# Third layer of a graph network on one core: DMA transposes in place of TensorE transposes, four PSUM places for four tiles, and a new split of the multiplying between ScalarE and VectorE

## The chip, the cores and the metric

One Trainium2 chip, one of its cores. The metric is the device time of one launch in microseconds (us); lower is better. The kernel before was timed three times: 11568.02, 11578.35 and 11596.62 us, median 11578.35 us.

## The reference, cut to what matters

Four message-passing layers run one after the other over the same graph: 12,500 nodes with 32 features, 200,000 edges sorted by their target node. Only the third layer is touched. For each edge it builds weights from the edge's own ten attributes and contracts them with the features of both end nodes:

```python
xs = concat([x[src, :8], x[dst, :8]])                  # 16 scalars per edge
xv = concat([x[src, 8:], x[dst, 8:]]).reshape(E,16,3)  # 16 vectors per edge
y1, y2 = spherical(edge_vec)                           # here: unit vectors
h = sqrt(2) * relu(emb @ W1 / sqrt(10))                # 10 -> 16 hidden, per edge
w = (h @ W2 / 4).reshape(E, 7, 16, 8)
s_out, g_out, v_out = ...                              # sums over u of x[e,u] * w[e,path,u,o]
edge_ftr = concat([tanh(s_out), tanh(g_out) * v_out]) * norm
out = segment_sum(edge_ftr, dst)
```

## The kernel before, in words

**Tiling.** The edges are padded to 128 x 1568: partition p holds the 1568 edges in a row, cut into NCH = 28 chunks of JC = 56 columns. A chunk has NG = 14 groups of G = 4 columns, and a column is a tile of 128 edges. Two groups together are one of NV = 7 split units (V = 8 columns). Chunks alternate between two buffers `b` of `zin`; `steps` writes the first two and last two chunks out and loops over the rest. So the layer has 28 x 14 = 392 groups and 1568 tiles.

**Idea of the layer.** The product of hidden values h[k] and features z[u] is not formed before the matrix multiplication. TensorE multiplies each tile's transposed features with the weight table `wz`, which gives 48 outputs x 16 hidden in PSUM (`y`, two halves of 384 columns, and 16 more columns that are the hidden layer). Then each of the 768 numbers of an edge is multiplied with the hidden value of its k and summed over k.

**One tile, in order.** The features are f32 and are multiplied in bf16 parts. ScalarE copies the high part (`split_high`, into `parts`, which the profile calls `ea`, line 605), GpSimd subtracts (`split_rest`, line 577), ScalarE copies the middle part (`split_mid`, line 605), GpSimd subtracts again (`split_low`, line 584). One such split serves two groups. TensorE transposes a group with 12 transposes (line 923) into banks 0 and 1, ScalarE copies them to `tz` in two instructions (line 605). TensorE runs `columns`: for each tile four matmuls of 400 columns (line 944) and two of 384 (line 949). ScalarE makes the hidden values (`relu2`, line 754, one a tile). VectorE multiplies tiles 0, 1 and 2 of a group (`product`, line 1486), ScalarE multiplies tile 3 in 16 instructions (line 744), VectorE sums over k, two tiles at a time (`sum_pair`, line 1496).

**Places.** PSUM has eight banks. Two hold the transposed tiles, six hold `y` with three places of two banks; `place = (0, 1, 0, 2)`: tiles 0 and 2 of a group share a place.

**What else runs in the layer.** GpSimd gathers the source rows of the next chunk, 56 indirect DMAs a chunk (line 482), five ahead of each split instruction. VectorE spreads the target rows over the chunk after (`spread_part`, line 1183, steps 0 to 3), combines the chunk before (`combine2`, lines 1447 to 1458, steps 4 to 6), scans it (`segment_part`, line 1158, steps 7 and 8) and projects the next one (`project`, lines 1472 to 1480, step 11). SyncE (SP) issues the plain DMAs.

**What sets the order.** Each engine runs a list of instructions written out by hand and waits on semaphores. On TensorE and ScalarE a step s issues the transposes of group s and the matmuls and products of group s - 1. On TensorE the transposes stand between the second and the third tile.

## Time and profile before

| | |
|---|---|
| time, median of three runs | 11578.35 us |
| time of the profiled execution | 11589.63 us |
| its span | 11587.8 us |
| granted TensorE clock, mean over the span | 0.829 |
| busy, share of the span: PE, DVE, ACT, POOL | 67%, 62%, 30%, 71% |
| third layer's matmuls (line 944), first and last start | 4521.3 and 7824.8 us |

PE is TensorE's matmuls, PEld its weight loads, DVE is VectorE, ACT ScalarE, POOL GpSimd, SP SyncE. The shares of the whole span are averages over four layers with different limits, and in the third one they are other ones; so the stretch of that layer is read by itself. An instruction whose start lies before the end of the one ahead of it overlaps with it: what it costs in a row of instructions is the time from start to start. A clock of 1.00 is 2.4 GHz and 0.50 is 1.2 GHz.

### The profile page before, as it was taken

What the parts mean: (1) busy time and instruction counts of PE and PEld (TensorE: products, weight loads), DVE (VectorE), ACT (ScalarE), POOL (GpSimd) and SP (SyncE); (2) the same over time, 40 slices, a digit from 0 to 9 for tenths busy, and PEclk for the clock granted to TensorE, in tenths of its full rate; (3) what the DMA queues carried; (4) which work ended last, traced back from release to release, by engine and by line L of the source; (5) the groups of instructions that cost most, each with busy time, mean ns of one, the idle gap of its engine ahead of it and who ended that gap; (6) DMA issues with size and microseconds to landing.
All of it is one profiled execution on the core that took longest, in us unless ns stands there. A gap on an engine that the chain in (4) does not pass through costs nothing.

```text
span 11587.8 us, 134976 instructions
## 1 busy us (share of the span) xinstructions
PE 7813.8 (67%) x40912; PEld 4336.1 (37%) x40912; DVE 7190.8 (62%) x12427; ACT 3470.4 (30%) x11176; POOL 8259.0 (71%) x8210
## 2 busy tenths in 40 slices
PE   2289999528888812666666666663877775877772
PEld 2245555314444401333333333331444442444441
DVE  9622332236666643999999999994555552655553
ACT  0034433200000003777777777770000001000000
POOL 6777777577777767767767676746777775777776
PEclk9966666569999956999999999996988885988886
DMA  3135444211111111111111111101111111111111
GB/s 126 16 51 69 62 61 61 36 21 32 31 31 32 34 36 23 24 31 24 30 25 29 26 24 31 24 19 29 30 30 30 30 30 27 30 30 30 30 30 27
DMA packets 909217, 402.55 MB, mean 35 GB/s; under 512 B 752361, under 2 KB 879606, under 8 KB 908525
## 3 DMA queue, kind: packets, MB, share of 16 engines
q1 hardware_dynamic: 658730, 269.24, 10.7%
q0 software_dynamic: 250048, 128.35, 7.8%
q8 instruction: 168, 2.75, 0.1%
q14 instruction: 271, 2.22, 0.1%
HBM read 227.06 MB, written 169.99 MB: 34 GB/s over the span
## 4 chain that ended last, share of the span: by engine, by line
POOL 51%; issue 22%; DVE 15%; PE 5%; ACT 5%; DMA 1%; DVEq 1%; ACTq 0%; POOLq 0%; SPq 0%
POOL zin L482 32%; POOL ea L482 6%; ACT prod L744 4%; POOL fetched L482 4%; DVE prod L1486 3%; DVE att L1496 3%; DVE fetched L1496 3%; PE psum L944 3%; POOL spread L487 3%; POOL dst_rows L482 2%; POOL att L482 2%; POOL qtemp L482 2%; DVE zout L1158 2%; DVE zin L1183 1%; PE psum L949 1%
## 5 line engine op out<-in xcount | busy, mean ns | idle before, releaser
L482 POOL DMA_INDIRECT zin<-table,idx x5432 | 5311.0, 978 | 1695.8 <-issue 1580.6
L887 PE MATMUL psum<-zin,dst_rows 128*128 128x448 bf16 (+1 forms) x17640 | 3715.2, 368 | 1016.9 <-DVE dst_rows L1278 1013.7
L887 PEld LDWEIGHTS psum<-zin,dst_rows 128*128 128x128 bf16 x17640 | 1743.4, 100 | 2728.1 <-DVE dst_rows L1278 1073.1
L944 PE MATMUL psum<-wz,tz 128*128 128x400 bf16 x6272 | 1484.1, 364 | 1131.6 <-DVE prod L1486 1126.9
L638 ACT ACTIVATE dst_rows<-ident,rest 128x128 f32<-128x128 f32 x843 | 337.9, 401 | 4179.4 <-PE psum L878 4179.4
L744 ACT ACTIVATE prod<-psum,hid 128x48 f32<-128x48 f32 x6272 | 1262.2, 391 | 100.8 <-PE psum L949 81.2
L944 PEld LDWEIGHTS psum<-wz,tz 128*128 128x128 bf16 x6272 | 597.6, 104 | 1750.0 <-DVE prod L1486 1262.6
L1486 DVE TENSOR_TENSOR prod<-psum,hid 128x768 f32<-128x768 f32 x1176 | 1082.5, 948 | 224.1 <-ACT hid L754 188.5
L1289 DVE TENSOR_TENSOR hid<-psum,dst_rows 128x448 f32<-128x448 f32 (+1 forms) x840 | 526.3, 627 | 982.7 <-PE psum L887 982.7
L605 ACT ACTIVATE tz<-psum 128x512 bf16<-128x512 bf16 (+4 forms) x1205 | 857.3, 759 | 755.7 <-PE psum L853 411.8
L1278 DVE TENSOR_TENSOR dst_rows<-psum,part_row 128x896 bf16<-128x896 f32 x843 | 909.2, 1078 | 16.7 <-DVE carry L1324 10.0
L482 POOL DMA_INDIRECT ea<-table,src_idx x728 | 688.9, 946 | 221.9 <-issue 221.9
L1317 DVE TENSOR_TENSOR_SCAN zout<-psum,carry,zin 128x56 f32<-128x56 f32 (+1 forms) x1792 | 425.4, 312 | 659.4 <-DMA zin<-table,idx 659.4
L949 PE MATMUL psum<-wz,tz 128*128 128x384 bf16 x3136 | 833.6, 350 | 0.0
L1293 DVE TENSOR_REDUCE zin<-hid 128x32 f32<-128x448 f32 (+1 forms) x840 | 792.9, 944 | 28.8
L867 PEld LDWEIGHTS psum<-w,hid 64*128 64x128 f32 x3136 | 577.1, 274 | 474.2 <-issue 463.7
L1496 DVE TENSOR_REDUCE fetched<-prod 128x96 f32<-128x1536 f32 x392 | 683.0, 1742 | 0.6 <-ACT prod L744 0.6
L1496 DVE TENSOR_REDUCE att<-prod 128x96 f32<-128x1536 f32 x392 | 683.0, 1742 | 0.0
L860 PE MATMUL psum<-tz,w 96*64 96x512 f32 x784 | 644.5, 918 | 0.3 <-ACT tz L605 0.3
L867 PE MATMUL psum<-w,hid 64*128 64x32 f32 x3136 | 622.8, 354 | 0.0
L482 POOL DMA_INDIRECT fetched<-rows,end_idx x500 | 502.2, 1004 | 157.8 <-issue 150.8
L577 POOL TENSOR_TENSOR rest<-zin,ea 128x768 f32<-128x768 f32 x196 | 323.9, 1652 | 368.0 <-ACT ea L605 365.7
(268 smaller groups left out, 7762.3 us busy)
## 6 DMA issues: line engine op xcount, KB each, us to landing
rows<-zout SPq DMA_DIRECT2D x112, 896.0 KB, 3.9
zin<-table,idx POOLq DMA_INDIRECT x5432
rows<-zout SPq DMA_DIRECT2D x28, 952.0 KB, 3.9
spread<-ea SPq DMA_DIRECT2D x33, 784.0 KB
zin<-in_a SPq DMA_DIRECT2D x28, 896.0 KB, 10.7
zin<-spread SPq DMA_DIRECT2D x28, 896.0 KB, 16.8
dst_rows<-spread SPq DMA_DIRECT2D x28, 896.0 KB
ea<-table,src_idx POOLq DMA_INDIRECT x728
```

The costliest lines, as they stand in the source:

```text
L482: return pool.indirect_dma_start(out=dst, out_offset=None, in_=src, in_offset=bass.IndirectOffsetOnAxis(ap=index, axis=0))
L605: return act.activation(dst, src, ACT.Copy)
L744: ins = act.activation(by_hidden[0][:, :, :, k], by_hidden[1][:, :, :, k], ACT.Copy, scale=hid[:, 0, 48 + k:49 + k])
L860: pe.matmul(bank[2 + g % 2][0:64, :], w01[:, :], tz[0:ZW, g % 2, 0:512], start=True, stop=True).then_inc(sem("hidden0"), 1)
L867: ins = pe.matmul(bank[4 + g % 2][:, j * F:(j + 1) * F], hid[0:64, g % 2, j * P:(j + 1) * P], w02[:, :], start=True, stop=True)
L887: ins = pe.matmul(picked_p[odd][:, 0:n], hot_rows[odd][:, way, :], thirds(k)[third][:, way, :], start=(way == 0 and third == 0), stop=(way ...
L944: ins = pe.matmul(y[:, place[j], 1, 0:NB], rows_[1 + r], wz[q][:, NA + r * NB:NA + (r + 1) * NB], start=(r == 0 and q == 0), stop=(r == 1 ...
L949: ins = pe.matmul(y[:, place[j], 0, 0:NA], rows_[0], wz[q][:, 0:NA], start=(q == 0), stop=(q == 1))
L1278: tt(hot_rows[odd], shown_p[odd].unsqueeze(1).broadcast_to([P, WAYS, P]), part_row[:, :].unsqueeze(2).broadcast_to([P, WAYS, P]), ALU.is_equal
L1293: dve.tensor_reduce(zrow(b, table_w[k])[:, POOLED + r, 0:w], line.rearrange("p v w -> p w v"), AX.X, ALU.add).then_inc(sem(f"chosen_row{k} ...
L1486: tt(prod[:, j].rearrange("p (a o k) -> p a o k", a=2, k=16), y[:, place[j], :, 0:NA].rearrange("p a (o k) -> p a o k", k=16), hid[:, 0, 1 ...
L1496: dve.tensor_reduce(eo[b][:, G * g + 2 * q:G * g + 2 * q + 2, :].rearrange("p j w -> p (j w)"), prod[:, 2 * q:2 * q + 2].rearrange("p j (o ...
```

## The change

1. The transposes leave TensorE. SP issues one DMA transpose for each group (12 blocks of 128 x 128 bf16, from `parts` to `tz`), 392 in all, between its other DMAs. With them go the 12 transposes of TensorE and the two copies of ScalarE per group.
2. `y` takes all eight banks: four places, one for each tile of a group.
3. In odd groups ScalarE multiplies tile 2 as well as tile 3; VectorE then multiplies two tiles instead of three. `prod` has six places instead of four.
4. `relu2` handles two tiles at a time, and waits for both tiles' matmuls.
5. ScalarE's part of the split stands behind its products, and the split is made one step earlier (`next_split`: v = (s + 3) // 2); GpSimd takes four rows a step instead of five, sixteen rows ahead, and VectorE projects in step 10.

```diff
-        turned01 = bank[0].bitcast(BF16).rearrange("p (j w) -> p j w", j=G)
...
+        y = psum[:, :].rearrange("p (j a w) -> p j a w", j=4, a=2)
+        def vector_products(cc, g):
+            return 5 * NG // 2 * cc + 5 * (g // 2) + 3 * (g % 2)
+        def product_place(g, j):
...
+            def load_a10(b, c):
                 hold(sp, sem("split2"), NV * (c - 1))
-                load_idx(2, b, c)
                 sp.dma_start(zrow(b, ZW)[:, :, ZA:ZE],
                              d["a10"].rearrange("(p j) w -> p j w", j=J)[:, cols(c), :]
                              ).then_inc(sem(f"loaded2_{b}"), 16)
-                if not isinstance(i, int):
...
+            for b in range(2):
+                load_idx(2, b, b)
+                load_a10(b, b)
+            sp.wait_ge(sem("spread"), 16 * NT * 3)
+            load_dst_rows(0)
+            load_dst_rows(1)
+            def turn(i, b, c, s):
+                n = c * NG + s
+                if s % 2 == 0:
+                    hold(sp, sem("split2"), c * NV + s // 2 + 1)
+                if not (isinstance(n, int) and n < 2):
+                    hold(sp, sem("column2"), G * (n - 1))
+                blocks = 3 * G * (s % 2)
+                sp.dma_start_transpose(
+                    tz_b[:, s % 2].rearrange("p j s e -> p (j s) e"),
+                    parts[:, (b + s // 2) % 2, blocks:blocks + 3 * G].rearrange("p j k f -> p (j k f)")
+                    ).then_inc(sem(f"transposed2_{s % 2}"), 16)
+                if s == 11 and not (isinstance(c, int) and c == 0):
+                    store_rows(2, i if b else i - 1, 1 - b, c - 1)
+                if isinstance(c, int) and c >= NCH - 2:
+                    return
+                if s == 2:
+                    load_idx(2, b, c + 2)
+                if s == 12:
+                    load_a10(b, c + 2)
+                    load_dst_rows(c + 2)
+            steps(sp, turn, 0)
...
             def step2(i, b, c, s):
-                if s < -(-JC // TAKES) and not (isinstance(c, int) and c >= NCH - 1):
-                    take_rows(i if b == 0 else i + 1, 1 - b, c + 1, TAKES * s, TAKES * (s + 1))
+                if s < NG - AHEAD:
+                    if not (isinstance(c, int) and c >= NCH - 1):
+                        take_rows(i if b == 0 else i + 1, 1 - b, c + 1, TAKES * (s + AHEAD), TAKES * (s + AHEAD + 1))
+                elif not (isinstance(c, int) and c >= NCH - 2):
+                    if s == NG - AHEAD:
+                        hold(pool, sem("split_rest"), NV * (c + 1))
+                    take_rows(i + 1, b, c + 2, TAKES * (s + AHEAD - NG), TAKES * (s + AHEAD - NG + 1))
                 if nxt := next_split(b, c, s):
-                    (split_rest if s % 2 == 0 else split_low)(*nxt)
+                    (split_rest if s % 2 else split_low)(*nxt)
...
             def step2(i, b, c, s):
-                at = behind(i, b, c, s, 1)
...
+                if isinstance(c, int) and c == NCH:
+                    return
+                n = c * NG + s
+                for pair in range(2):
+                    relu2(n, s, pair)
+                act.wait_ge(sem("relu2"), 2 * n + 2)
+                after(act, sem("summed2"), 2 * n - 2)
+                if s % 2:
+                    scale_tile(s, 2)
+                scale_tile(s, 3)
+                if nxt := next_split(b, c, s):
+                    (split_high if s % 2 else split_mid)(*nxt)
+                if s == 3 and not (isinstance(c, int) and c == 0):
                     tanh2(1 - b, c - 1)
-            def relu2(at, j):
...
+            def scale_tile(g, j):
+                to, of = [t.rearrange("p a (o k) -> p a o k", k=16) for t in
+                          (prod[:, product_place(g, j)].rearrange("p (a o) -> p a o", a=2), y[:, j, :, 0:NA])]
+                for k in range(16):
+                    ins = act.activation(to[:, :, :, k], of[:, :, :, k], ACT.Copy,
+                                         scale=hid[:, g % 2, 16 * j + k:16 * j + k + 1])
+                ins.then_inc(sem("act_wide2" if j == 2 else "act_product2"), 1)
+            def relu2(n, g, pair):
+                act.wait_ge(sem("column2"), G * n + 2 * pair + 2)
+                act.activation(hid[:, g % 2, 32 * pair:32 * (pair + 1)].rearrange("p (j k) -> p j k", k=16),
+                               y[:, 2 * pair:2 * pair + 2, 1, 3 * P:NB], ACT.Relu).then_inc(sem("relu2"), 1)
...
-                at = behind(i, b, c, s, 1)
...
+                n, done = c * NG + s, vector_products(c, s)
+                pe.wait_ge(sem(f"transposed2_{s % 2}"), 16 * (NG // 2 * c + s // 2 + 1))
+                for j in range(G):
                     if j == 3:
-                        after(pe, sem("act_product2"), m)
+                        after(pe, sem("act_product2"), n)
+                    elif j == 2 and s % 2 == 0:
+                        after(pe, sem("act_wide2"), NG // 2 * c + s // 2)
                     else:
-                        after(pe, sem("product2"), 3 * m + (0, -1, 1)[j])
-                    rows_ = [tz_b[:, g % 2, j, q] for q in range(3)]
+                        after(pe, sem("product2"), done - (3 if s % 2 else 2) + j + 1)
+                    rows_ = [tz_b[:, s % 2, j, q] for q in range(3)]
                     for r in range(2):
                         for q in range(2):
-                            ins = pe.matmul(y[:, place[j], 1, 0:NB], rows_[1 + r],
...
+                            pe.matmul(y[:, j, 1, 0:NB], rows_[1 + r],
+                                      wz[q][:, NA + r * NB:NA + (r + 1) * NB],
+                                      start=(r == 0 and q == 0), stop=(r == 1 and q == 1))
                     for q in range(2):
-                        ins = pe.matmul(y[:, place[j], 0, 0:NA], rows_[0], wz[q][:, 0:NA],
+                        ins = pe.matmul(y[:, j, 0, 0:NA], rows_[0], wz[q][:, 0:NA],
                                         start=(q == 0), stop=(q == 1))
                     ins.then_inc(sem("column2"), 1)
...
-            def product(n, j):
...
+            def product(n, g, j):
+                dve.wait_ge(sem("relu2"), 2 * n + j // 2 + 1)
+                tt(prod[:, product_place(g, j)].rearrange("p (a o k) -> p a o k", a=2, k=16),
+                   y[:, j, :, 0:NA].rearrange("p a (o k) -> p a o k", k=16),
+                   hid[:, g % 2, 16 * j:16 * (j + 1)].unsqueeze(1).unsqueeze(1).broadcast_to([P, 2, 24, 16]), ALU.mult
                    ).then_inc(sem("product2"), 1)
-            def sum_pair(n, b, g, q):
-                dve.wait_ge(sem("product2"), 3 * n + 2 + q)
-                if q:
+            def sum_pair(cc, b, g, q):
+                n, done = cc * NG + g, vector_products(cc, g)
+                if q == 0:
+                    dve.wait_ge(sem("product2"), done + 2)
+                else:
+                    if g % 2:
+                        dve.wait_ge(sem("act_wide2"), NG // 2 * cc + g // 2 + 1)
+                    else:
+                        dve.wait_ge(sem("product2"), done + 3)
                     dve.wait_ge(sem("act_product2"), n + 1)
+                pair = product_place(g, 2 * q)
                 dve.tensor_reduce(eo[b][:, G * g + 2 * q:G * g + 2 * q + 2, :].rearrange("p j w -> p (j w)"),
-                                  prod[:, 2 * q:2 * q + 2].rearrange("p j (o k) -> p (j o) k", k=16),
+                                  prod[:, pair:pair + 2].rearrange("p j (o k) -> p (j o) k", k=16),
                                   AX.X, ALU.add).then_inc(sem("summed2"), 1)
             def step2(i, b, c, s):
                     _, bb, cc, g = at
                     n = cc * NG + g
                     after(dve, sem("summed2"), 2 * n - 1)
-                    product(n, 0)
+                    product(n, g, 0)
                     if not (isinstance(cc, int) and cc == 0 and g == 0):
-                        sum_pair(n - 1, bb if g else 1 - bb, (g - 1) % NG, 1)
...
+                        sum_pair(cc if g else cc - 1, bb if g else 1 - bb, (g - 1) % NG, 1)
+                    product(n, g, 1)
+                    if g % 2 == 0:
+                        product(n, g, 2)
+                    sum_pair(cc, bb, g, 0)
```

ScalarE's list, before, in the middle of a chunk (`ea` is `parts`, `hid` the hidden values; two groups):

```order
422 L754 ACTIVATE hid<-psum 128x16 [waits hidden2] x2
423 L605 ACTIVATE tz<-psum 128x4x256 [waits column2,transposed2]
424 L605 ACTIVATE tz<-psum 128x4x128
425 L754 ACTIVATE hid<-psum 128x16 [waits hidden2]
426 L605 ACTIVATE ea<-rest 128x24x32 [waits split_rest]
427 L754 ACTIVATE hid<-psum 128x16 [waits hidden2]
428 L744 ACTIVATE prod<-psum,hid 128x48 [waits column2,summed2,relu2]
429 L744 ACTIVATE prod<-psum,hid 128x48 x15
430 L754 ACTIVATE hid<-psum 128x16 [waits hidden2] x2
```

and now (an even group, an odd one, and the split's middle part of the next):

```order
306 L784 ACTIVATE hid<-psum 128x32 [waits column2] x2
307 L777 ACTIVATE prod<-psum,hid 128x48 [waits summed2,relu2]
308 L777 ACTIVATE prod<-psum,hid 128x48 x15
309 L644 ACTIVATE ea<-rest 128x24x32 [waits split_rest]
310 L784 ACTIVATE hid<-psum 128x32 [waits column2] x2
311 L777 ACTIVATE prod<-psum,hid 128x48 [waits summed2,relu2]
312 L777 ACTIVATE prod<-psum,hid 128x48 x31
313 L644 ACTIVATE ea<-zin 128x24x2x32 [waits transposed2_1,transposed2_0]
```

The copies to `tz` are gone, the split part (`ea<-rest`, `ea<-zin`) moved from the middle of a group's work to behind its products, and every second group has 32 product instructions.

TensorE's list, before, from one group's transposes to the next group's:

```order
547 L944 MATMUL psum<-wz,tz 128x400 [waits product2,transposed_copied2]
548 L944 MATMUL psum<-wz,tz 128x400 x3
549 L949 MATMUL psum<-wz,tz 128x384 x2
550 L944 MATMUL psum<-wz,tz 128x400 [waits product2]
551 L944 MATMUL psum<-wz,tz 128x400 x3
552 L949 MATMUL psum<-wz,tz 128x384 x2
553 L923 MATMUL psum<-ident_b,ea 128x128 [waits transposed_copied2]
554 L923 MATMUL psum<-ident_b,ea 128x128 x11
555 L944 MATMUL psum<-wz,tz 128x400 [waits product2]
```

and now, the last two tiles of an odd group and the first of the next even one (`transposed2_0` is the semaphore of the DMA transposes of even groups):

```order
530 L954 MATMUL psum<-wz,tz 128x400 [waits product2]
531 L954 MATMUL psum<-wz,tz 128x400 x3
532 L958 MATMUL psum<-wz,tz 128x384 x2
533 L954 MATMUL psum<-wz,tz 128x400 [waits act_product2]
534 L954 MATMUL psum<-wz,tz 128x400 x3
535 L958 MATMUL psum<-wz,tz 128x384 x2
536 L954 MATMUL psum<-wz,tz 128x400 [waits product2,transposed2_0]
```

Nothing stands between the tiles any more, and each group's first matmul waits for a DMA.

SP's list has 392 DMA transposes in it. The transpose of every even group waits for `split2`, the end of GpSimd's `split_low`, and in step 12 of a chunk two plain loads (`load_a10`, `load_dst_rows`) stand between two transposes.

## Rows read from the trace of the kernel before

**Rows 1.** Stretch; busy us of PE, PEld, DVE, ACT, POOL; clock, DMA share, GB/s

```profile
4600.00:7700.00 3100.00, 2026.38 (x13164) 1139.95 (x13164) 2906.21 (x3939) 2293.04 (x8444) 2147.34 (x1826) 0.92 0.14 27
```

**Rows 2.** Timeline of DVE, the same copy in two chunks: start us, us, instruction

```profile
6013.37 0.18 DVE L1162 COPY carry<-zout 128x32 f32<-128x32 f32 x1
...
6132.32 0.18 DVE L1162 COPY carry<-zout 128x32 f32<-128x32 f32 x1
```

**Rows 3.** Waits, 4600 to 7700: who waited for whom, us in total, times, longest

```profile
PE psum L944 <- DVE prod L1486: 1067.2, 635, 4.9
ACT hid L754 <- PE psum L944: 579.3, 436, 4.9
DVE prod L1486 <- ACT hid L754: 173.9, 118, 2.6
```

**Rows 4.** Timeline of DVE, one group without any extra work, and what follows

```profile
6039.92 0.95 DVE L1486 TENSOR_TENSOR prod<-psum,hid 128x768 f32<-128x768 f32 x1
6040.79 1.74 DVE L1496 TENSOR_REDUCE att<-prod 128x96 f32<-128x1536 f32 x1
6042.44 1.81 DVE L1486 TENSOR_TENSOR prod<-psum,hid 128x768 f32<-128x768 f32 x2
6044.17 1.74 DVE L1496 TENSOR_REDUCE att<-prod 128x96 f32<-128x1536 f32 x1
6048.51 0.96 DVE L1486 TENSOR_TENSOR prod<-psum,hid 128x768 f32<-128x768 f32 x1 [2.59 <-ACT hid L754]
```

**Rows 5.** Groups of instructions, 4600 to 7700: busy us, mean ns | idle before, releaser

```profile
L482 POOL DMA_INDIRECT zin<-table,idx x1460 | 1543.5, 1057 | 409.9 <-issue 366.9 <-ACT ea L605 16.8 <-POOL ea L584 16.4
L744 ACT ACTIVATE prod<-psum,hid 128x48 f32<-128x48 f32 x5856 | 1178.5, 391 | 95.8 <-PE psum L949 76.5 <-ACT hid L754 18.9
L605 ACT ACTIVATE tz<-psum 128x1024 bf16<-128x1024 bf16 x732 | 567.0, 847 | 114.4 <-PE psum L923 112.6
L923 PE MATMUL psum<-ident_b,ea 128*128 128x128 bf16 x4392 | 305.6, 219 | 0.0
L577 POOL TENSOR_TENSOR rest<-zin,ea 128x768 f32<-128x768 f32 x183 | 302.4, 1652 | 309.5 <-ACT ea L605 307.4
L605 ACT ACTIVATE ea<-zin 128x1536 bf16<-128x1536 f32 x183 | 271.6, 1484 | 0.0
L754 ACT ACTIVATE hid<-psum 128x16 f32<-128x16 f32 x1463 | 270.1, 242 | 594.2 <-PE psum L944 579.3 <-issue 4.4
L605 ACT ACTIVATE ea<-rest 128x768 bf16<-128x768 f32 x183 | 154.1, 842 | 0.0
```

**Rows 6.** Timeline of PE, before and after VectorE's `project` in step 11

```profile
6034.15 0.84 PE L944 MATMUL psum<-wz,tz 128*128 128x400 bf16 x4
...
6035.15 0.83 PE L923 MATMUL psum<-ident_b,ea 128*128 128x128 bf16 x12
6040.93 1.52 PE L944 MATMUL psum<-wz,tz 128*128 128x400 bf16 x4 [4.94 <-DVE prod L1486]
...
6042.88 1.54 PE L944 MATMUL psum<-wz,tz 128*128 128x400 bf16 x4
...
6046.65 0.84 PE L944 MATMUL psum<-wz,tz 128*128 128x400 bf16 x4
```

**Rows 7.** Busy time by engine in two short stretches, columns as in rows 1

```profile
6015.00:6020.00 5.00, 4.94 (x20) 2.20 (x19) 4.88 (x4) 2.81 (x13) 4.21 (x5) 0.66 0.97 370
...
6040.00:6045.00 5.00, 4.07 (x13) 1.96 (x14) 5.00 (x6) 1.85 (x3) 0.67 (x1) 0.50 0.01 0
```

**Rows 8.** DMA issues, 4600 to 7700: KB each, median us from issue to landing

```profile
rows<-zout SPq DMA_DIRECT2D x26, 896.0 KB, 4.2
...
zin<-in_a SPq DMA_DIRECT2D x26, 280.0 KB, 6.4
```

**Rows 9.** Timeline of SP, one plain load

```profile
6014.78 0.33 SPq L442 DMA_DIRECT2D dst_rows<-spread  x1
```

105 lines of the change are left out of this document (18 added, 87 removed).

## The prediction

> **What bounds the kernel now.** I read first the busy time by engine over the third layer's steady stretch, since the page's shares are means over four layers. There VectorE is busy 2906 of 3100 us, 94%; ScalarE 74%, GpSimd 69%, TensorE 65% at a mean clock of 0.92 [rows 1]. Next the period: the same copy of VectorE comes back after 118.95 us [rows 2], and the layer is 28 such chunks. So VectorE works 111.5 us of a chunk and idles 7.4. Then the waits: TensorE waits 1067 us for VectorE's products, ScalarE 579 us for TensorE, VectorE 174 us for ScalarE's hidden values [rows 3]. The reader is to see a ring in which VectorE is nearly always the late one: its 7.4 us are what the ring costs beyond VectorE's own work.
>
> What VectorE pays is taken from start to start [rows 4]: a product 0.87, two of them 1.73, so 0.865 each; a sum 1.65. A chunk has 42 products and 28 sums, 82.5 us; the other 29.0 of its 111.5 are spreading, combining, scanning and projecting, which lie in steps 0 to 8 and 11 (10 after the change).
>
> **The change part by part.** All sums are for a chunk; times 28 they go onto the profiled execution's 11589.6 us, which is 11 us above the median of the three runs, and these 11 us are taken off at the end.
>
> *VectorE.* Seven products fewer: 7 x 0.865 = 6.1 us. Its work falls to 105.5. If the 7.4 us of idling stayed, the chunk would take 112.9. That is the prize.
>
> *ScalarE.* It gains 7 x 3.22 us of products (1178.5 us over 366 groups) and loses 14 x 1.55 of copies to `tz` [rows 5], and half of its hidden-value instructions. A pair of groups costs it now 3 x 3.22 + 1.48 + 0.84 + 4 x 0.2 = 12.8 us, before 2 x 3.22 + 2 x 1.55 + 1.48 + 0.84 + 8 x 0.18 = 13.3. A seventh of the old period is 17.0. Not the bound by its sum.
>
> *TensorE.* The 12 transposes of a group, 0.83 us (305.6 over 366 groups), go: 11.7 us [rows 5]. Four tiles at 1.00 us each remain at the clock's upper level [rows 6]: 56 us of work in some 118. As it was waiting for VectorE anyway, this brings nothing directly; what it does to the clock is below.
>
> *GpSimd.* Same instructions: 56 gathers at 1.34 with their gaps, 14 subtractions at 1.65 [rows 5], together some 98 us. Beside 105.5 it is close, not first.
>
> *The DMA transpose.* The trace of before has none, so it is bounded. From below: 896 KB land 4.2 us after their issue [rows 8] and such a load runs at 370 GB/s [rows 7], 2.5 us, which leaves 1.7 fixed; the 384 KB of a group then take 1.1 + 1.7 = 2.8 us. From above: the attribute load of 7168 pieces of 40 bytes lands after 6.4 us [rows 8], so 0.66 ns a piece; 384 KB in pieces of 32 bytes (16 elements), 12,288 of them, would take 8.1 + 1.7 = 9.8 us. I take 3.8, twice the straight copy's engine time: both sides are regular and 256 bytes of a partition belong together in one block, which is nearer to the large copies. The Trainium skill's page DMA: Bandwidth & Descriptors (Latency and other measured facts) has an effective 261 GB/s for a DMA transpose with a non-contiguous middle dimension: an estimate from it is 1.5 + 1.7 = 3.2 us, and the chunk below would be 4 us shorter, about no change. No run here shows that yet.
>
> *The new ring.* The old ring had the split ahead of ScalarE's products and two groups in flight between transposes and matmuls. Now an even group's matmuls wait for this row of steps, which begins when ScalarE ends its products of the last even group: `split_mid` 0.84, `split_low` 1.65, issue 0.33 [rows 9], transpose 3.8, four tiles 4.0, hidden values 0.2, 16 product instructions 3.22, and again `split_mid`. That is 14.0 us for a pair, if nothing else is late. Behind the waiting transpose on SP stand the odd group's transpose and the plain DMAs; behind TensorE's wait all tiles of both groups; and VectorE waits for these. VectorE's load for a pair is 5 x 0.865 + 4 x 1.65 = 10.9 us plus its other work, 29.0 over six pairs, 4.8 each: 15.7, and 10.9 in the pair of steps 12 and 13. So the ring is the longer one in one pair of seven, with 1.7 us to spare in the six others.
>
> *The clock.* In this ring TensorE idles from its last odd tile (which begins when `split_mid` does) to the transpose's landing: 0.84 + 1.65 + 0.33 + 3.8 - 1.0 = 5.6 us, in every pair. Before, the idling of 4.94 us behind VectorE's projection is what the rows show such a gap to do: the tiles after it take 1.95 us instead of 1.00 (40.93 to 42.88), and only the fourth is fast again [rows 6]; the granted clock of that stretch is 0.50 [rows 7]. Three tiles took 5.72 us instead of 3.0: 2.7 more. With the transposes gone from between the tiles, TensorE is also emptier over all. I let every pair pay 2.7: a ring of 16.7 us, now above VectorE's 15.7 in all seven pairs: 7 x 16.7 = 116.9. The bounds of this term are 0 and 3.8 (all four tiles slow).
>
> *What the ring and VectorE cost each other.* TensorE's first tiles wait for VectorE's products, so the two rows of steps are not independent and the longer one is a floor. Before, this cost 7.4 us over VectorE's work. I keep half, 3.7; bounds 0 and 7.4.
>
> *Two loads ahead of a transpose.* In step 12 the attribute load (4.7 us on the queue) and the target rows (2.5) stand ahead of the transpose of group 13. It lands 11.0 us after its turn where a group lasts 8.5: up to 2.5 late, I take 1.0. The gathers' earlier start and the larger `prod` I cost at nothing: what hides them is GpSimd's 20 us of slack.
>
> *Start.* The second split's `split_low` now stands behind 20 gathers instead of 10: 10 x 1.34 = 13 us once, I take 12.
>
> Sum: 116.9 + 3.7 + 1.0 = 121.6 against 118.95, +2.65; times 28 = +74; +12 for the start; 11589.6 + 86 = 11676, and 11 off: **11,665 us**.
>
> **The rivals.** *The prize is paid (faster).* The clock holds, or the idling is shorter because `split_mid` is reached early, and VectorE's 15.7 stays the longer row: 6 x 15.7 + 14.0 + 3.7 = 111.9, -7.05 x 28 + 12 = -185: 11,393 us; without the 3.7 it is 11,290. For it: before, TensorE's clock fell mostly behind VectorE's extra work, the mean is 0.92 [rows 1], and ScalarE, GpSimd and TensorE are all under 85% of the new period. Against: the gap of 5.6 us is made of four steps in a row, none of which can overlap.
>
> *The pieces are small (much slower).* The transpose takes up to 9.8 us. The ring is then 14.0 + 6.0 + 3.8 = 23.8, the chunk 166.6, +47.7 x 28: 12,925 us; half way, at 6.8, 20.8 a pair and 145.6, +26.7 x 28: 12,340 us. From 5.5 us of transpose on even a warm ring is as long as VectorE's 15.7. For it: small pieces are the one thing that made a DMA slow here [rows 8]. Against: nothing in the rows says that a transpose writes so.
>
> *One block after the other (far slower).* If the 12 blocks of a transpose go in turn, each with the fixed 1.7 us of a load, one takes 20.4 us and the two of a pair, on one queue, 40.8: 285.6 a chunk, +166.6 x 28: 16,250 us. For it only that SP sends one instruction for 12 blocks; against it that the plain loads spread over all 16 DMA engines (share 0.97, rows 7). The Trainium skill's page VectorE: DVE Perf Modes (The three transpose paths) gives 1309 ns to a 128 x 128 bf16 transpose by DMA against 390 on TensorE; by that rule, taken in turn, a group's would be an estimate of 15.7 us, 31.4 a pair, and 220 a chunk. No run here shows it yet.
>
> *Nothing moves.* With a transpose of 3.2 us, or a clock term of 2 instead of 2.7, the chunk is within 1 us of the old one.
>
> **How the numbers follow.** Forecast, 11,620 to 11,770 us: 0.40. No change: 0.12. Faster: 0.28. Small pieces: 0.14. In turn: 0.06. Within 0.3% (35 us) is about what a measurement of this kernel can't tell from no change. Faster by more 0.28, within 0.12, slower by more 0.40 + 0.14 + 0.06 = 0.60. The range leaves out the last case, the slower half of the small pieces, and the faster end below the rival's 11,393: 11,360 to 12,400. Beside it the likeliest case's own range is 11,620 to 11,770.
>
> **What would show it.** In the profile after: 35 products and 28 sums on VectorE a chunk, busy 105 us, and idle over 12, put down to ScalarE's hidden values, which wait for TensorE; TensorE's matmuls waiting for the DMA transpose at even groups, over 4 us each, with the clock of the layer under 0.85; transposes landing 3 to 5 us after their issue; GpSimd waiting for ScalarE's parts; a period of 120 to 124 us. A transpose landing after 6 us or more gives the third case; matmuls that wait for products and not for the DMA, with a clock above 0.9, the faster one. The forecast is wrong if the chunk is under 118.

## The result, and the profile after

The changed kernel took 11837.1 us in the median of four runs (11801.19 to 11838.62); the kernel before, run beside it, 11587.49 us (11568.02 to 11608.02). The ratio is 1.0208, with a 95% interval of 1.018 to 1.0235; the medians lie 250 us apart. The kernel is clearly slower, though the interval leaves open whether by more than 2% or by less. The forecast of 11,665 us was a slowdown of 87 us against the 11578.35 us it started from. The time lies in the wide range and outside the likeliest case's own one (11,620 to 11,770).

The layer first. Stretch of the layer in the kernel after; columns as in [rows 1]:

```profile
4600.00:7900.00 3300.00, 1988.39 (x8760) 943.69 (x8760) 2914.46 (x3735) 2252.60 (x9878) 2152.23 (x1825) 0.82 0.37 68
```

VectorE, 94% busy before, is 88% busy, and the clock went from 0.92 to 0.82. The period is in the same copy as in [rows 2], 125.94 us apart here:

```profile
6007.00 0.18 DVE L1171 COPY carry<-zout 128x32 f32<-128x32 f32 x1
...
6132.94 0.18 DVE L1171 COPY carry<-zout 128x32 f32<-128x32 f32 x1
```

Over 22 chunks this copy comes every 126.65 us, and every 118.7 us before. So a chunk is 8 us longer, 223 us over 28; some 25 lie outside the steady chunks. Busy share times period gives VectorE 111.9 us of work a chunk and 14.8 of idling; before, with the period of 118.7, it was 111.3 and 7.4. Both halves need an explanation: seven products fewer took nothing off the work, and the idling doubled.

Waits of the kernel after, 4600 to 7600 us, against [rows 3]:

```profile
ACT hid L784 <- PE psum L958: 916.6, 492, 5.3
PE psum L954 <- DMA tz<-ea: 737.5, 175, 8.9
POOL rest L609 <- ACT ea L644: 542.7, 155, 8.5
PE psum L954 <- DVE prod L1494: 371.4, 249, 5.8
DVE prod L1494 <- ACT hid L784: 275.6, 94, 8.3
```

TensorE now waits more for the DMA transpose than for VectorE's products, 4.2 us a time. The transpose is not slow in itself: from issue to landing it takes a median of 4.7 us (DMA issues of the kernel after, 4600 to 7900 us):

```profile
tz<-ea SPq DMA_TRANSPOSE x366, 4.7
```

Where it stands is what hurts. This is one turn of the ring in a pair of groups with little extra work, from one `split_mid` to the next (timeline of the kernel after; start us, us, instruction, idle before and who ended it):

```profile
6175.78 0.96 ACT L644 ACTIVATE ea<-rest 128x768 bf16<-128x768 f32 x1
...
6176.92 1.65 POOL L616 TENSOR_TENSOR ea<-rest,ea 128x768 bf16<-128x768 f32 x1 [2.23 <-ACT ea L644]
...
6183.02 1.51 PE L954 MATMUL psum<-wz,tz 128*128 128x400 bf16 x4 [4.54 <-DMA tz<-ea]
...
6184.96 1.54 PE L954 MATMUL psum<-wz,tz 128*128 128x400 bf16 x4
...
6186.94 1.53 PE L954 MATMUL psum<-wz,tz 128*128 128x400 bf16 x4
6187.18 0.20 ACT L784 ACTIVATE hid<-psum 128x32 f32<-128x32 f32 x1 [0.74 <-PE psum L958]
6187.41 0.96 DVE L1494 TENSOR_TENSOR prod<-psum,hid 128x768 f32<-128x768 f32 x1 [3.45 <-ACT hid L784]
...
6189.83 0.20 ACT L784 ACTIVATE hid<-psum 128x32 f32<-128x32 f32 x1 [2.46 <-PE psum L958]
...
6190.14 3.22 ACT L777 ACTIVATE prod<-psum,hid 128x48 f32<-128x48 f32 x16
...
6193.09 0.96 ACT L644 ACTIVATE ea<-rest 128x768 bf16<-128x768 f32 x1
```

It is the row of steps of the forecast, 17.3 us long: `split_mid` to `split_low` 1.1, `split_low` 1.65, from its end to the first matmul 4.45, from there to ScalarE's products 7.1 (four tiles in 6.8 instead of 4.0), and 2.95 to the next `split_mid`. The granted clock was 0.50 in the first two tiles, 0.64 in the third and 1.00 in the fourth. VectorE's two groups have 10.9 us of products and sums, and it idles 3.45 us in it for the hidden value.

Then the work of VectorE. Groups of instructions of the kernel after, 4600 to 7600 us (busy us, mean ns, idle before):

```profile
L1494 DVE TENSOR_TENSOR prod<-psum,hid 128x768 f32<-128x768 f32 x829 | 771.4, 947 | 293.8 <-ACT hid L784 275.6 <-DVE carry L1171 5.1 <-DVE carry_in L1199 5.1
...
L1192 DVE TENSOR_TENSOR_SCAN zin<-pen,carry_in,dst_rows 128x56 f32<-128x56 f32 (+1 forms) x761 | 266.4, 421 | 0.0
L1167 DVE TENSOR_TENSOR_SCAN zout<-keep,carry,zout 128x56 f32<-128x56 f32 (+1 forms) x736 | 218.2, 371 | 0.0
...
L1489 DVE TENSOR_TENSOR zin<-zin,qtemp 128x896 f32<-128x896 f32 x24 | 48.6, 2027 | 0.8
```

In the same stretch of the kernel before, the two scans took 337 and 314 ns, and the last instruction of the projection 1092 ns. A product takes what it took, 947. Two places show what happens, both beside a subtraction of GpSimd (timeline of the kernel after):

```profile
6023.88 2.22 POOL L609 TENSOR_TENSOR rest<-zin,ea 128x768 f32<-128x768 f32 x1 [6.59 <-ACT ea L644]
...
6024.64 2.41 DVE L1489 TENSOR_TENSOR zin<-zin,qtemp 128x896 f32<-128x896 f32 x1
...
6193.33 3.31 DVE L1192 TENSOR_TENSOR_SCAN zin<-pen,carry_in,dst_rows 128x56 f32<-128x56 f32 x8
...
6194.23 1.82 POOL L616 TENSOR_TENSOR ea<-rest,ea 128x768 bf16<-128x768 f32 x1 [1.11 <-ACT ea L644]
```

L1489 begins inside L609, stands until that is over and ends 0.95 us after it: 2.41 us instead of 1.09. Eight scans, 1.91 us without company (from 6182.05 us, for one), take 3.31 with L616 among them.

### The profile page after: what moved, and what is told of

The parts are those of the page before. It is cut to its first block, busy times and chain, and to the rows that moved or that the text cites. A ratio compares the mean times of both kernels' runs of the same rounds, so it can differ in the third digit from the quotient of the medians.

```text
span 11836.3 us, 125099 instructions
## 1 busy us (share of the span) xinstructions
PE 7748.4 (65%) x36208; PEld 4110.2 (35%) x36208; DVE 7201.0 (61%) x12231; ACT 3434.2 (29%) x12744; POOL 8281.3 (70%) x8210
## 4 chain that ended last, share of the span: by engine, by line
POOL 53%; issue 20%; DVE 9%; ACT 7%; PE 7%; DMA 4%; SPq 1%; DVEq 0%; POOLq 0%; ACTq 0%
POOL zin L514 32%; POOL ea L514 6%; ACT prod L777 5%; POOL fetched L514 4%; PE psum L954 4%; DMA tz<-ea 3%; POOL spread L519 2%; POOL dst_rows L514 2%; POOL att L514 2%; POOL qtemp L514 2%; DVE att L1511 2%; DVE prod L1494 2%; PE psum L958 2%; DVE zout L1167 2%; DVE fetched L1511 1%
## 5 line engine op out<-in xcount | busy, mean ns | idle before, releaser
L954 PE MATMUL psum<-wz,tz 128*128 128x400 bf16 x6272 | 1670.5, 399 | 1771.2 <-DMA tz<-ea 1227.0
L777 ACT ACTIVATE prod<-psum,hid 128x48 f32<-128x48 f32 x9408 | 1865.3, 435 | 40.9 <-issue 1.9
L954 PEld LDWEIGHTS psum<-wz,tz 128*128 128x128 bf16 x6272 | 658.4, 113 | 2561.8 <-issue 1365.1
L1494 DVE TENSOR_TENSOR prod<-psum,hid 128x768 f32<-128x768 f32 x980 | 912.1, 947 | 380.6 <-ACT hid L784 360.6
L1287 DVE TENSOR_TENSOR dst_rows<-psum,part_row 128x896 bf16<-128x896 f32 x843 | 908.5, 1078 | 16.7 <-DVE carry L1333 10.0
L958 PE MATMUL psum<-wz,tz 128*128 128x384 bf16 x3136 | 913.8, 379 | 0.0
L609 POOL TENSOR_TENSOR rest<-zin,ea 128x768 f32<-128x768 f32 x196 | 335.6, 1712 | 681.9 <-ACT ea L644 681.1
L1511 DVE TENSOR_REDUCE fetched<-prod 128x96 f32<-128x1536 f32 x392 | 683.3, 1743 | 5.4 <-ACT prod L777 2.1
L1192 DVE TENSOR_TENSOR_SCAN zin<-psum,carry_in,zin 128x56 f32<-128x56 f32 (+1 forms) x896 | 204.7, 310 | 614.7 <-DMA zin<-spread 614.7
```

What stands on the lines that cost most here:

```text
L777: ins = act.activation(to[:, :, :, k], of[:, :, :, k], ACT.Copy, scale=hid[:, g % 2, 16 * j + k:16 * j + k + 1])
L954: pe.matmul(y[:, j, 1, 0:NB], rows_[1 + r], wz[q][:, NA + r * NB:NA + (r + 1) * NB], start=(r == 0 and q == 0), stop=(r == 1 and q == 1))
L958: ins = pe.matmul(y[:, j, 0, 0:NA], rows_[0], wz[q][:, 0:NA], start=(q == 0), stop=(q == 1))
L1287: tt(hot_rows[odd], shown_p[odd].unsqueeze(1).broadcast_to([P, WAYS, P]), part_row[:, :].unsqueeze(2).broadcast_to([P, WAYS, P]), ALU.is_equal
L1494: tt(prod[:, product_place(g, j)].rearrange("p (a o k) -> p a o k", a=2, k=16), y[:, j, :, 0:NA].rearrange("p a (o k) -> p a o k", k=16), ...
L1511: dve.tensor_reduce(eo[b][:, G * g + 2 * q:G * g + 2 * q + 2, :].rearrange("p j w -> p (j w)"), prod[:, pair:pair + 2].rearrange("p j (o k ...
```

## The experiments

In all of them the period is that of the repeated copy, and VectorE's work and idling are its busy share in the layer times the period. The chunk is that of the profiled execution, the time the median of four to ten runs, each set with its own runs of the kernel before beside it.

| kernel | us | ratio to before, 95% interval | chunk | VectorE works / idles |
|---|---|---|---|---|
| before | 11587 | 1 | 118.7 | 111.3 / 7.4 |
| after | 11837 | 1.0208 (1.018 to 1.0235) | 126.65 | 111.9 / 14.8 |
| e2_no_dma | 11762 | 1.0149 (1.0132 to 1.0166) | 124.65 | 111.9 / 12.8 |
| e3_warm | 11867 | 1.0239 (1.0222 to 1.0256) | 129.7 | 112.0 / 17.7 |
| e1_ahead | 11707 | 1.0104 (1.0084 to 1.0123) | 122.5 | 112.9 / 9.6 |
| e4_small_sub | 11662 | 1.0059 (1.0042 to 1.0075) | 121.2 | 104.8 / 16.4 |
| f2_single | 11815 | 1.0199 (1.0182 to 1.0216) | 126.65 | 110.2 / 16.4 |
| f3_vector3 | 11671 | 1.0075 (1.0058 to 1.0092) | 121.3 | 115.3 / 6.0 |
| f1_between | 11554 | 0.9972 (0.9961 to 0.9984) | 117.65 | 111.9 / 5.8 |
| f4_between_single | 11559 | 0.9968 (0.9956 to 0.9979) | 117.9 | 111.8 / 6.1 |
| g2_before_scale | 11562 | 0.9971 (0.9961 to 0.998) | 117.9 | 105.7 / 12.2 |
| g4_between_vector3 | 11568 | 0.9975 (0.996 to 0.9989) | 118.4 | 115.9 / 2.5 |
| g1_between_ahead | 11484 | 0.9913 (0.9896 to 0.9929) | 115.2 | 109.7 / 5.4 |
| h1_scale_ahead | 11474 | 0.9911 (0.9894 to 0.9927) | 113.9 | 104.7 / 9.1 |
| h2_g1_no_dma | 11455 | 0.9884 (0.9867 to 0.99) | 113.9 | 108.8 / 5.1 |
| g3_between_small | 11417 | 0.9847 (0.9831 to 0.9864) | 111.9 | 105.1 / 6.8 |

**Is it the transpose's latency?** `e2_no_dma` leaves out the transposes of all groups but the first two, so its results are not the layer's. An even group's matmuls wait for the split instead, and ScalarE's `split_high` no longer waits for transposes. The edit, cut:

```diff
+                if isinstance(n, int) and n < 2:
                     sp.dma_start_transpose(
...
+                elif s % 2 == 0:
+                    pe.wait_ge(sem("split2"), c * NV + s // 2 + 1)
```

> Leaves out the DMA transposes of all groups but the first two (TensorE multiplies what those left in tz); an even group's matmuls still wait for GpSimd's second subtraction. Theory R: 4.7 us go from the ring of each pair and 1.4 us of SP's issue with it; the pair falls from 18.1 to VectorE's own load, the chunk to 109 to 114 us, 11350 to 11480 us. Rival C: the ring was not the pace, the chunk falls by 2 to 4 us only, over 11700 us. If the transposes cost more than the wait for them (contention), scans and copies of VectorE get shorter than 0.31 us where no subtraction overlaps.

Measured: 2.0 us a chunk less, 75 us, as the rival had it and far from the 109 to 114 us of theory R. Taking 4.7 us out of a row of steps that comes seven times a chunk gave back 2. From the first product of a pair to that of the next, the last three pairs of a chunk got shorter by 5.6 us together, and the first four longer by 3.7. The second number isn't settled; in part it is VectorE's scans, which take longer still beside GpSimd (see below). What stands close behind the transposes can be seen in the timeline of this kernel:

```profile
6188.07 6.29 ACT L779 ACTIVATE prod<-psum,hid 128x48 f32<-128x48 f32 x32
...
6190.47 0.85 PE L959 MATMUL psum<-wz,tz 128*128 128x400 bf16 x4 [1.35 <-DVE prod L1499]
...
6191.16 0.49 PE L963 MATMUL psum<-wz,tz 128*128 128x384 bf16 x2
...
6193.95 1.73 ACT L645 ACTIVATE ea<-zin 128x1536 bf16<-128x1536 f32 x1
...
6195.33 0.53 ACT L786 ACTIVATE hid<-psum 128x32 f32<-128x32 f32 x2
6195.81 0.96 DVE L1499 TENSOR_TENSOR prod<-psum,hid 128x768 f32<-128x768 f32 x1 [1.48 <-ACT hid L786]
```

The lines of TensorE are those of tile 1 of the next even group, so the first pair is in PSUM at 6191.65. The hidden values come at 6195.33, 3.7 us later, since ScalarE is held by the odd group's 32 products and by `split_high` behind them. VectorE idles, and with it the tiles that wait for its products. Between 4600 and 7600 us the first hidden values of an even group come 2.5 us behind their tiles in the mean, against 1.1 in the kernel after; and ScalarE's products are 24.8% of the chain of work that ended last, against 17.4%. In the kernel after, the wait for the transpose seems to have hidden a part of this row.

**Is it the clock?** `e3_warm` adds 30 matmuls, whose results nobody reads, ahead of each even group's wait for the transpose.

```diff
+                if s % 2 == 0 and not (isinstance(n, int) and n == 0):
+                    pe.wait_ge(sem("product2"), done - 1)
+                    for _ in range(30):
+                        pe.matmul(y[:, 0, 1, NB:512], ident_b[:, :], wz[0][:, 0:512 - NB], start=True, stop=True)
```

> The changed kernel with 30 matmuls of 112 columns that nobody reads before each even group's wait for its transpose (4 to 5 us of TensorE work in the gap). Theory R with the clock as a part of it: the granted clock of the layer rises from 0.82 to over 0.93, the tiles behind a gap take 1.0 instead of 1.95 us, the chunk falls by 5 to 15 us, 11400 to 11700 us. Rival: the clock is a result, not a cause, and the time stays within 50 us of 11837, or rises because the additional matmuls are still running when the transpose lands.

Measured: 30 us slower than after. Its row of the layer:

```profile
4600.00:7600.00 3000.00, 2024.77 (x12633) 1126.19 (x12630) 2595.05 (x3326) 1998.72 (x8775) 1902.23 (x1620) 0.83 0.39 67
```

TensorE works more and its clock is 0.83 instead of 0.82. The 30 matmuls took 1.65 us in the median and 3.0 at most, where 4 to 5 were meant, so most of each gap stayed empty. Whether a warm TensorE would pay isn't settled: this didn't warm it. What is settled is that the clock isn't what parts the good orders from the bad: f1_between is 283 us faster at 0.82.

**Is it the place of the split?** `e1_ahead` keeps the order and makes the split one group earlier; `f1_between` puts it between the two hidden-value instructions, ahead of the products. The edit of `e1_ahead`, cut (ScalarE's and GpSimd's parts trade odd and even steps with it):

```diff
-            v = (s + 3) // 2
+            v = (s + 4) // 2
...
-                    (split_high if s % 2 else split_mid)(*nxt)
+                    (split_mid if s % 2 else split_high)(*nxt)
```

> The split is made one group earlier still: high part behind the products of even groups, middle part behind those of odd ones, GpSimd's subtractions with them; nothing else differs from the changed kernel (chunk 126.7 us, before 118.7). Theory R (the ring split, transpose, matmuls of the next even group sets the pace, with 4.7 us for the transpose): the transpose of an even group no longer follows the split of the same pair, TensorE's waits for the DMA (803 us between 4600 and 7900) fall under 200 us, the clock rises from 0.82 to 0.90 or more, the chunk falls to 113 to 118 us, the time to about 11450 to 11600 us. Rival C (VectorE's additional work behind GpSimd's subtractions, some 6 us a chunk, is what was lost): the subtractions only move, VectorE stays as slow, the chunk falls by no more than 3 us: over 11750 us.

```diff
-                for pair in range(2):
-                    relu2(n, s, pair)
+                relu2(n, s, 0)
+                if nxt := next_split(b, c, s):
+                    (split_high if s % 2 else split_mid)(*nxt)
+                relu2(n, s, 1)
...
                 scale_tile(s, 3)
-                if nxt := next_split(b, c, s):
-                    (split_high if s % 2 else split_mid)(*nxt)
```

> Undoes one part of the change: ScalarE's split part stands again between its hidden values for tiles 0 and 1 and those for tiles 2 and 3, ahead of the products, in the changed kernel. Theory C (the split's place behind the products put GpSimd's subtractions beside VectorE's scans and copies, 7 us a chunk): VectorE's busy time falls from 111.9 to under 108 us a chunk, its scans' mean from 0.37 and 0.42 to under 0.34 us, the chunk by 5 to 10 us (3.2 us of ring a pair go too), time 11560 to 11700 us. Rival: the overlap comes from GpSimd's own cadence of four gathers a step and not from the place of the split; then busy time and scans stay, the time is within 50 us of 11837.

Measured: 130 us and 283 us faster than after. In e1_ahead TensorE's wait for the transpose is all but gone (3.1 us instead of 737.5), as theory R asked, but the clock stays at 0.83, VectorE still idles 9.6 us a chunk, and the time lies between the two forecasts. Two waits of VectorE and TensorE in f1_between, 4600 to 7600 us:

```profile
PE psum L954 <- DVE prod L1494: 797.1, 526, 5.9
...
DVE prod L1494 <- ACT hid L784: 98.0, 57, 4.0
```

VectorE's wait for hidden values falls from 275.6 to 98.0 us, and TensorE waits for VectorE again. One edit of the order thus makes up for the whole loss. It does so by idle time alone: the work of VectorE stays at 111.9, where theory C had it fall under 108, so the time came out just below C's range for another reason than C's. The two edits part the gain roughly: e1_ahead frees the transpose and leaves the hidden values behind products and split, for 130 us; f1_between frees both.

**Is it the pairing of hidden values, or ScalarE's load?** `f2_single` makes one hidden-value instruction a tile, as before; `f3_vector3` takes tile 2 from ScalarE again.

```diff
-                for pair in range(2):
-                    relu2(n, s, pair)
+                for j in range(G):
+                    relu2(n, s, j)
...
```

> Undoes one part of the change: one hidden-value instruction a tile instead of one for two tiles, so that VectorE's first product of a group waits for one tile and not for two. Theory P (VectorE's idle time, 14.8 us a chunk against 7.2 before, comes from the pair's wait, 1 to 2 us a group at the lower clock): idle time falls by 4 to 10 us a chunk, time 11580 to 11730 us. Rival: the second tile waits for VectorE's own second product of the group before and is late anyway: gain under 2 us a chunk, over 11780 us.

```diff
-                if s % 2:
-                    scale_tile(s, 2)
                 scale_tile(s, 3)
...
```

> Undoes one part of the change: ScalarE multiplies only tile 3, VectorE tiles 0 to 2 in every group. VectorE gets 6.1 us a chunk more, ScalarE 20 less. If VectorE's work is the pace: +6 us a chunk, about 12000 us. If ScalarE's 6.4 us of products in odd groups are in the ring (theory R for ScalarE): the ring loses 3.2 us a pair, 22 a chunk, VectorE's idle time falls by more than 6 us and the time is at or below 11837 us.

Measured: 22 us less for the first, not beyond what the intervals leave open; 166 us less for the second, although VectorE got seven products back. In the order with the split in between the answers differ: the pairing is again worth nothing, and seven products on ScalarE or on VectorE come out level (`g4_between_vector3`: 4.0 us more work, 3.3 less idling). The first was no better than f1_between alone, so the two theories had looked at one wait; the second came out below both of its ranges. Their expectations:

> f1 and f2 together: the split part between the hidden values of tile 1 and tile 2, one hidden-value instruction a tile. If theories C and P hold side by side, the gains add up: 10 to 18 us a chunk, 11350 to 11560 us, below the kernel before. If they are one wait seen twice, it is no better than the better of the two by more than 30 us.

> f1 with ScalarE multiplying tile 3 only: what is left of the change are the DMA transposes, eight banks and the earlier split. VectorE works 6.1 us a chunk more than in f1: if it is the pace, 117.7 + 6 = 123 to 124 us, 11700 to 11740 us, slower than before. If ScalarE's products in odd groups were still in the ring, part of it comes back: 119 to 122 us, 11590 to 11680 us.

**Is VectorE's additional work GpSimd's doing?** `e4_small_sub` leaves out 21 of the 24 blocks of both subtractions, in the order of after; `g3_between_small` does so in that of f1_between. One of the two edited places:

```diff
-                pool.tensor_tensor(rest, zrow(b, ZW)[:, v * V:(v + 1) * V, :].rearrange(
+                few = 3 * V if isinstance(c, int) and c == 0 and v < 2 else 3
+                pool.tensor_tensor(rest[:, 0:few], zrow(b, ZW)[:, v * V:(v + 1) * V, :].rearrange(
...
```

> Leaves out 21 of the 24 blocks of each of GpSimd's two subtractions, so that they take some 0.25 instead of 1.65 us. Theory C: VectorE's scans and copies overlap with them for an eighth of the time, VectorE's busy time a chunk falls from 112 to some 106 us, and the chunk by 6 us for that and by at most 1.4 us a pair for the shorter ring: 111 to 117 us, 11430 to 11600 us. Theory R alone: only the ring's 1.4 us a pair, 10 us a chunk at the most, and VectorE's busy time stays at 112. What tells them apart is VectorE's busy time and the mean of its scans, 0.371 and 0.422 us now, 0.31 where nothing overlaps.

> f1 with 21 of 24 blocks left out of each of GpSimd's subtractions. Theory C': in f1 too VectorE loses some 6 us a chunk behind them (1.34 instead of 0.62 us in combine2, 1.5 to 2.2 us instead of 0.31 in single scans). VectorE's busy time falls from 111.9 to 105 to 106 us a chunk, idle stays about 6, chunk 110 to 112.5 us, 11330 to 11410 us: the prize of the seven products. Rival: the freed time turns into idling, as in e4, where 7 us less of work gave 5.4: over 11450 us.

Groups of e4_small_sub, 4600 to 7600 us:

```profile
L1194 DVE TENSOR_TENSOR_SCAN zin<-pen,carry_in,dst_rows 128x56 f32<-128x56 f32 (+1 forms) x800 | 193.4, 315 | 0.0
L1169 DVE TENSOR_TENSOR_SCAN zout<-keep,carry,zout 128x56 f32<-128x56 f32 (+1 forms) x768 | 181.5, 314 | 0.0
...
L1491 DVE TENSOR_TENSOR zin<-zin,qtemp 128x896 f32<-128x896 f32 x25 | 27.6, 1103 | 0.9
```

The scans are back at 315 and 314 ns, L1491 (after's L1489) at 1.10 us, and VectorE works 104.8 us: the 105.5 of the forecast, near enough. The time did not follow all the way in the order of after: 11,662 us, above the 11,430 to 11,600 of theory C, as the idling grew from 14.8 to 16.4 us a chunk. In f1_between's order it falls by 137 us with nearly the same idling (6.8 against 5.8). That is the prize of the seven products, eaten by what happens beside GpSimd's subtractions. The shorter subtractions also shorten the ring by 1.3 us, so not all of the 137 need be the overlap's; the 6.8 us of work are.

In f1_between itself the same loss has other victims (groups, then a timeline):

```profile
L609 POOL TENSOR_TENSOR rest<-zin,ea 128x768 f32<-128x768 f32 x180 | 344.8, 1916 | 220.3 <-ACT ea L644 218.2
...
L1198 DVE COPY carry_in<-zin 128x8 f32<-128x8 f32 x25 | 37.0, 1478 | 0.9
```

```profile
4938.88 3.74 DVE L1167 TENSOR_TENSOR_SCAN zout<-keep,carry,zout 128x56 f32<-128x56 f32 x16
4940.53 3.57 POOL L616 TENSOR_TENSOR ea<-rest,ea 128x768 bf16<-128x768 f32 x1 [3.42 <-ACT ea L644]
...
4942.65 1.48 DVE L1171 COPY carry<-zout 128x32 f32<-128x32 f32 x1
```

Here the scans were first: all 16 run at full speed and the subtraction, begun in their midst, takes 3.57 us instead of 1.65. Then a copy of 32 elements a partition, 0.18 us elsewhere, takes 1.48 and ends as the subtraction does. In this place whoever came first went on, and the other stood. A row of scans is not safe for that: at 6193.33 in the kernel after the scans were first too, and still the subtraction ran nearly at full speed (1.82) while one scan stood for 1.70 us. The Trainium skill has a rule for it in SBUF — State Buffer (Who interferes with whom): a VectorE instruction with two SBUF inputs, and copies or scalar operations in a two-port mode, contend with GpSimd for a port pair that they share; the pair is "an exclusive lock", whoever issues first in a two-port mode "fully blocks" the other, and reductions never take part. By that rule the products, one input of which is in PSUM, and the sums are spared; the traces agree (947 and 1743 ns in all of these kernels).

**Do the two losses add up?** `g2_before_scale` puts the split behind both hidden-value instructions, ahead of the products; `g1_between_ahead` is f1_between with e1_ahead's edit, `h1_scale_ahead` is g2_before_scale with it.

```diff
                     relu2(n, s, pair)
+                if nxt := next_split(b, c, s):
+                    (split_high if s % 2 else split_mid)(*nxt)
...
                 scale_tile(s, 3)
-                if nxt := next_split(b, c, s):
-                    (split_high if s % 2 else split_mid)(*nxt)
```

> f1 with ScalarE's split part one place later: behind all hidden values, ahead of the products. Theory W (what cost the time is that the next group's first hidden values stand behind the split in ScalarE's list, and the split behind 3.2 or 6.4 us of products): here both are free of it, the time is within 60 us of f1's 11554. Rival (the place between the hidden values matters since ScalarE idles there while TensorE makes tiles 2 and 3): the split's 0.8 and 1.5 us add to ScalarE's row, 5 to 9 us a chunk, 11690 to 11800 us.

> f1 (split between the hidden values, chunk 117.7 us, VectorE busy 111.9 and idle 5.8 of it) and e1 (the split one group earlier) together. If the wait for the transpose is still part of VectorE's idling: idle falls to 2 to 4 us, 11450 to 11520 us. If VectorE alone is the pace now: within 30 us of f1's 11554.

> The kernel after the change with two things moved on ScalarE: the split part stands behind all of a group's hidden values and ahead of its scaled products, and it is the split of the group after next instead of the next one. Two losses have been seen so far: the ring through ScalarE (a late split holds up the next group's transposes, TensorE and VectorE) and VectorE's additional 6 us a chunk behind GpSimd's subtractions. Theory ring plus overlap, in which the two are separate and add up: one group earlier took 2.4 us a chunk from the order with the split between the pairs (117.65 to 115.2); here it takes away the idle time that this place cost (12.2 us a chunk, against 5.8), so 105.7 of work and 5.5 to 8 idle give 111 to 114 us a chunk, 11,370 to 11,450 us. Rival, the idle time is the price of being undisturbed: VectorE's first product of a group waits for the hidden values in either order, and the period stays at 115 to 118, 11,480 to 11,560 us. Rival, the overlap comes back once the split is early: work 110 to 112, the period at 115 to 118 again.

The layer in g1_between_ahead, and in h1_scale_ahead:

```profile
4600.00:7600.00 3000.00, 1946.44 (x8757) 893.40 (x8758) 2858.19 (x3749) 2250.80 (x9868) 2137.98 (x1809) 0.85 0.41 75
```

```profile
4600.00:7600.00 3000.00, 1956.45 (x8869) 883.13 (x8870) 2759.45 (x3771) 2246.34 (x10000) 2163.28 (x1816) 0.87 0.42 75
```

In g2's place the subtractions meet few scans, and the work is 105.7, but VectorE idles 12.2: the same 117.9 as f1. g1's gain over f1 is 2.4 us a chunk, but its idling fell by 0.4 only, to 5.4 and not to the 2 to 4 of its theory; some 2.2 us are less work. With g2's place and the split one group earlier 9.1 of the 12.2 remain, more than the 5.5 to 8 of the first theory: the profiled chunk is 1.3 us shorter than g1's, while the medians, 11,474 and 11,484 us, can't be told apart. Part of that idling is thus the price of the place, and why it costs 9 where g1 idles 5.4 stays open. Either version beats the kernel before by 0.9% and the kernel after by 3.0%.

**What do the transposes still cost?** `h2_g1_no_dma` is g1 with e2's edit.

> The version with the split between the pairs and one group earlier (11,484 us, 115.2 us a chunk), with the DMA transposes left out for all but the first two groups (the kernel leaves that part of the computation out, the matmuls read what lies in the buffers). Theory ring: with the split a whole group earlier, the transpose's 1.4 us of issue and 4.7 us to landing lie beside other work, so the time stays within 30 us of 11,484. Rival, the transposes' latency is still on the path even in this order: 1 to 4 us a chunk less, 11,360 to 11,455 us. Rival, the transposes' traffic takes room from the gathers and other transfers: then the gathers' waits fall with it, and VectorE's idle time goes below 5.4 us a chunk.

Measured: 29 us less than g1, on the border of two forecasts: within the 30 of the first theory, and at 11,455 us and 1.3 us a chunk less just inside the rival's range as well. The two intervals overlap slightly (0.9867 to 0.99 and 0.9896 to 0.9929). VectorE's idling is the same within 0.3 us. So in an order that has room for them the transposes cost some 0.3% of the program, and whether it is nothing stays open.

## Why the prediction was wrong, point by point

*What held.* The direction and its mechanism: TensorE waiting for the transpose at even groups (175 times, 4.2 us each), VectorE for ScalarE's hidden values, GpSimd for ScalarE's parts (542.7 and 110.7 us in that stretch), a clock under 0.85, idling over 12. The period of 120 to 124 us and the 105 us of work were not met (126.65 and 111.9). The transpose was taken at 3.8 us and lands after 4.7; its issue holds SP for 1.42 us, where 0.33 was taken from a plain load [rows 9] and counted ahead of it; the two together were put at 4.13 us and take 4.45 in the ring shown above. One turn of the ring was put at 16.7 us and takes 17.3 there. The 3.2 us that the prediction estimated beside its sum were further off. "Small pieces" and "one block after another" are out, with 4.7 us to landing for all 12 blocks. The Trainium skill's 1309 ns for one block (VectorE: DVE Perf Modes, The three transpose paths), taken 12 times, would be 15.7 us; the trace shows 4.7, so the blocks of one instruction do not go in turn at that price each.

*The step that failed first: "a ring of 16.7 us, now above VectorE's 15.7 in all seven pairs: 7 x 16.7 = 116.9".* VectorE's 29.0 us of other work were spread evenly, 4.8 on each of six pairs. They aren't even. From the first product of a pair to that of the next, the kernel before took 15.9, 17.1, 16.3, 19.8, 14.8, 19.6 and 15.2 us, and VectorE worked 15.8, 16.8, 16.0, 19.4, 12.0, 17.1 and 14.1 of them. A ring is a floor in each pair, not in their mean. With 0.865 off each pair's work and 16.7 as the least, six pairs have 16.7 and one 18.6: 118.8 instead of 116.9. With the 3.7 and 1.0 kept as they were that is 123.5, where 126.65 was measured: 1.9 of the 5 us that were missing.

Most of the rest is in the two sizes that follow, the work and the turn. In the kernel after VectorE works 17.1, 17.7, 14.8, 20.6, 17.5, 11.2 and 13.1 us in its pairs. With this work and a ring of 16.7 the sum is 123.0, and with the ring of 17.3 it is 125.0, without the 3.7 and 1.0; 1.6 us are left for those. This sum is worked out after the fact, and it is an account, not a proof. The pairs of the kernel after are 17.6, 19.0, 15.3, 20.9, 19.1, 16.7 and 18.0 us; the third is under such a floor, though with the second it makes 34.3, two turns of 17.2. And it breaks down where the ring is made shorter: for e2_no_dma, with its own work and a ring of 12.9 (17.3 less the 4.45 that end with the transpose), it gives 113.8 us, where 124.65 was measured. A second row of steps must hold VectorE there.

*The step that was missing: ScalarE's order.* ScalarE was dismissed by its sum ("Not the bound by its sum"). The ring counted the even group's 3.22 us of products, but nothing that stands behind the odd group's: 6.3 us of products and 1.4 of `split_high`, and only then the next hidden values. e2_no_dma shows this row once the transposes are gone, f1_between what it and the products in the ring cost together: 283 us, more than the whole loss. f1_between gains its 9 us in the first, fifth, sixth and seventh pair (1.4, 2.4, 2.3 and 3.4) and nothing in the others. Late hidden values are no loss by themselves: in f1_between they come 1.5 us behind their tiles in even groups, but VectorE idles only 0.55 us before an even group's first product in the mean, against 1.2 in e2_no_dma.

*The term of the wrong size: "Its work falls to 105.5".* It stayed at 111.9. GpSimd was only weighed by its sum ("some 98 us", with 20 us of slack), and its subtractions moved onto VectorE's scans and projection. e4_small_sub gives the term back, 104.8, and so does g2_before_scale, which does no more than move the split: 105.7. The other parts of the change (eight banks, four gathers a step, the projection in step 10) were in all runs, so what they add or take by themselves is not shown. The rule of the shared port pair, cited above, bore on it and was not weighed. [rows 4] could not have shown it, since products and sums are the kinds that don't stall.

*The clock term* (2.7 us a pair) was near in the ring shown above: four tiles took 6.8 us instead of 4.0. As a cause it is not shown; e3_warm did not warm TensorE, and the best orders have 0.85 and 0.87.

*Two loads ahead of a transpose* (1.0). SP's own timeline in the kernel after:

```profile
6033.62 1.42 SPq L471 DMA_TRANSPOSE tz<-ea  x1
6035.39 0.67 SPq L453 DMA_DIRECT2D zin<-in_a  x1
6036.42 4.09 SPq L447 DMA_DIRECT2D dst_rows<-spread  x1
6040.72 1.49 SPq L471 DMA_TRANSPOSE tz<-ea  x1
```

The issue of the target rows takes 4.09 us there. The last pair of a chunk takes 18.0 us against the ring's 17.3, which is near the 1.0; that the two loads cause it is not shown, as no run moved them. *The gathers* were costed at nothing; VectorE's projection, now in step 10, waited 28.9 us for them in 3000, 1.2 us a chunk.

One sentence of the prediction contradicts its own sum. With a transpose of 3.2 us its chunk is 117.4, and with a clock term of 2 it is 116.7: 1.6 and 2.3 us under the old period, not within 1.

## What to carry to other kernels

Price a ring for each step it passes, against that step's own load, and not against a mean. An engine that is busy 70% can still be the bound by its order: ask of each instruction that is put behind others who waits for what stands behind it; here copies of 0.8 and 1.5 us, moved ahead of 3.2 and 6.3 us of products, were worth 2.4% of the program. And before VectorE's work is cut or moved, look at what GpSimd does at the same time: its scans, copies and instructions with two inputs in SBUF stalled beside GpSimd's subtractions; sums and products out of PSUM did not.
